# Deeper pipeline for the MLP blocks of a mixture of experts: another order on TensorE and two buffers for each intermediate

## What was changed

m_xT, m_z, m_hT and the PSUM banks of z and of its transpose are doubled; the second banks are those which the KAN loop uses later. One more block is in flight: a step now transposes the rows of block b+2, multiplies block b+1 by W1, transposes z of block b, and multiplies block b-1 by W2. The waits of the steps are moved accordingly, the gathers run one block further ahead (one more gather in each stage), and the semaphore m_y_free falls away, its wait being covered by m_rows_ready. The four expert numbers of a round come from a new table whose row ii holds them, instead of from position 2*ii of the old one. The number of rounds stays.

```diff
-LEAD = 4
+LEAD = 5
...
+    k.mlp_window = sb("mlp_window", [P, NS // 2, 4], I32)
...
+                by_pair = tab[:, 0].rearrange("p (i u) -> p i u", u=2)
+                nc.vector.tensor_copy(k.mlp_window[:, :, 0:2], by_pair)
+                nc.vector.tensor_copy(k.mlp_window[:, 0:NS // 2 - 1, 2:4], by_pair[:, 1:NS // 2])
...
-        m_xT = sb("m_xT", [P, P])
-        m_z = sb("m_z", [P, F])
-        m_hT = sb("m_hT", [P, FC, P])
+        m_xT = [sb(f"m_xT{u}", [P, P]) for u in range(2)]
+        m_z = [sb(f"m_z{u}", [P, F]) for u in range(2)]
+        m_hT = [sb(f"m_hT{u}", [P, FC, P]) for u in range(2)]
...
+        m_z_ps = [z_bank, m_z_bank]
+        m_zT_ps = [b[:].rearrange("p (c t) -> p c t", c=FC) for b in (znT_bank, m_zT_bank)]
...
+        def pair_experts(eng, ii):
+
+            window = k.mlp_window[0:1, bass.ds(ii, 1)].rearrange("p o u -> p (o u)")
+            return load_experts(nc, eng, window)
...
-                def m_round(i, ii, u, first):
-
-                    if not first:
-                        pool.wait_ge(m_stored[u], ii * 16)
-                    pool.sem_inc(m_y_free, 1)
-                    pool.wait_ge(m_turned, i + 2)
+                def m_round(i, u):
+
+                    pool.wait_ge(m_turned, i + 3)
                     pool.wait_ge(m_rows_ready, i + 1)
                     pool.sem_inc(noted, 1)
-                    m_gather(1 - u, m_rows[u][:, 0:1])
+                    m_gather(u, m_rows[u][:, 0:1])
                     pool.wait_ge(m_y_ready, i + 2)
                     pool.sem_inc(noted, 1)
                     m_scatter(u, m_rows[u][:, 1:2])
...
                 m_turn(0, 1)
+                pe.wait_ge(m_xT_ready, 1)
+                m_turn(1, 1)
                 pe.wait_ge(k.mlp_loaded[n], 16 * N_MLP)
                 pe.sem_inc(m_y_ready, 1)
-                by_w1(0, mlp_experts(pe, 1, 1)[0])
+                by_w1(1, mlp_experts(pe, 1, 1)[0])
                 turn(0)
                 with pe.Fori(0, pairs) as ii:
+                    e_pair = pair_experts(pe, ii)
                     for u in range(2):
                         i = 2 * ii + u
-                        if u == 0:
-                            e_pair = mlp_experts(pe, i, 4)
-                        m_turn(1 - u, ii + 1 + u)
-                        by_w2(i, e_pair[u])
-                        pe.wait_ge(m_z_ready, i + 1)
-                        for c in range(FC):
-                            last = nc.tensor.transpose(m_zT_ps[:, c], m_z[:, c * P:(c + 1) * P], k.ident[:])
-                        last.then_inc(m_zT_done, 1)
-                        by_w1(i + 1, e_pair[u + 2])
+                        pe.wait_ge(m_xT_ready, i + 2)
+                        m_turn(u, ii + 2)
+                        by_w1(u, e_pair[u + 2])
+                        turn_z(i + 1, 1 - u)
+                        by_w2(i, u, e_pair[u])
...
                     dve.wait_ge(m_y_done, blocks + 1)
-                    dve.wait_ge(m_y_free, blocks + 1)
+                    dve.wait_ge(m_rows_ready, blocks + 1)
...
-                nc.vector.memset(m_hT[:], 0.0).then_inc(m_cleared, 1)
-                dve.wait_ge(m_turned, 1)
-                nc.vector.tensor_copy(m_xT[:], m_xT_ps[:, 0:P]).then_inc(m_xT_ready, 1)
+                nc.vector.memset(m_hT[0][:], 0.0).then_inc(m_cleared, 1)
+                m_take_x(1, 1)
+                m_take_x(2, 0)
                 e_first = kan_experts(dve, 1, 2)
+                m_take_z(1, 1, mlp_experts(dve, 1, 1)[0])
                 affine0(0, e_first[0])
                 with dve.Fori(0, pairs) as ii:
-                    e_pair = mlp_experts(dve, 2 * ii, 4)
+                    e_pair = pair_experts(dve, ii)
                     for u in range(2):
                         i = 2 * ii + u
-                        dve.wait_ge(m_z_done, i + 1)
-                        nc.vector.tensor_tensor(m_z[:], m_z_ps[:], k.mlp_b1[:, bass.ds(e_pair[u + 1], 1)],
-                                                ALU.add).then_inc(m_z_ready, 1)
-                        dve.wait_ge(m_turned, i + 2)
-                        nc.vector.tensor_copy(m_xT[:], m_xT_ps[:, 0:P]).then_inc(m_xT_ready, 1)
+                        m_take_x(i + 3, 1 - u)
+                        m_take_z(i + 2, u, e_pair[u + 2])
                         m_take_y(i, u, e_pair[u])
```

More of the change, by code:

```diff
@@ L554, in moe_blocks @@
         m_x_in = [sb(f"m_x_in{u}", [P, C]) for u in range(2)]
-        m_xT = sb("m_xT", [P, P])
-        m_z = sb("m_z", [P, F])
-        m_hT = sb("m_hT", [P, FC, P])
+        m_xT = [sb(f"m_xT{u}", [P, P]) for u in range(2)]
+        m_z = [sb(f"m_z{u}", [P, F]) for u in range(2)]
+        m_hT = [sb(f"m_hT{u}", [P, FC, P]) for u in range(2)]
         m_y = [sb(f"m_y{u}", [P, C]) for u in range(2)]
         m_rows = [sb(f"m_rows{u}", [P, 2], I32) for u in range(2)]
-        m_xT_ps, m_z_ps, m_zT_bank, m_y_bank = bank("m_xT_ps"), bank("m_z_ps"), bank("m_zT_ps"), bank("m_y_ps")
-        m_zT_ps = m_zT_bank[:].rearrange("p (c t) -> p c t", c=FC)
+        m_xT_ps, m_z_bank, m_zT_bank, m_y_bank = bank("m_xT_ps"), bank("m_z_ps"), bank("m_zT_ps"), bank("m_y_ps")
         m_y_ps = m_y_bank[:, 0:C]
@@ L565, in moe_blocks @@
         m_z_done, m_z_ready, m_zT_done = sem("m_z_done"), sem("m_z_ready"), sem("m_zT_done")
-        m_hT_ready, m_y_done, m_y_ready, m_y_free = (sem("m_hT_ready"), sem("m_y_done"), sem("m_y_ready"),
-                                                     sem("m_y_free"))
+        m_hT_ready, m_y_done, m_y_ready = sem("m_hT_ready"), sem("m_y_done"), sem("m_y_ready")
         m_cleared, m_rows_ready = sem("m_cleared"), sem("m_rows_ready")
@@ L681, in _ @@
                 pool.sem_inc(y_free, 1)
-                pool.wait_ge(m_turned, 1)
-                m_gather(0, k.rows_of[:, 3, 0:1])
+                for b in range(2):
+                    pool.wait_ge(m_turned, b + 1)
+                    m_gather(b, k.rows_of[:, 3 + b, 0:1])
                 for u in range(2):
-                    m_round(u, 0, u, True)
+                    m_round(u, u)
                 pool.wait_ge(turned, 1)
@@ L689, in _ @@
                     for u in range(2):
-                        m_round(2 * ii + u, ii, u, False)
+                        m_round(2 * ii + u, u)
                 pool.wait_ge(turned, 2)
                 gather(rows_first[:, 2])
-                pool.wait_ge(m_stored[0], pairs * 16)
-                pool.sem_inc(m_y_free, 1)
                 pool.wait_ge(m_rows_ready, 2 * pairs + 1)
@@ L742, in _ @@
                 pool.wait_ge(m_loaded[0], pairs * 16 + 32)
-                pool.wait_ge(m_loaded[1], pairs * 16 + 16)
+                pool.wait_ge(m_loaded[1], pairs * 16 + 32)
                 pool.wait_ge(loaded, rounds * 16 + 64)
@@ L755, in m_turn, with by_w1, turn_z, by_w2 @@
                     nc.tensor.transpose(m_xT_ps[:, 0:P], m_x_in[u][:], k.ident[:]).then_inc(m_turned, 1)
-                def by_w1(block, e):
-                    pe.wait_ge(m_xT_ready, block + 1)
-                    nc.tensor.matmul(m_z_ps[:], m_xT[:], k.mlp_w1[:, bass.ds(e, 1)], start=True,
+                def by_w1(u, e):
+                    nc.tensor.matmul(m_z_ps[u][:], m_xT[u][:], k.mlp_w1[:, bass.ds(e, 1)], start=True,
                                      stop=True).then_inc(m_z_done, 1)
-                def by_w2(blocks, e):
-                    pe.wait_ge(m_hT_ready, blocks + 1)
-                    pe.wait_ge(m_y_ready, blocks + 1)
+                def turn_z(slot, u):
+                    pe.wait_ge(m_z_ready, slot)
                     for c in range(FC):
-                        last = nc.tensor.matmul(m_y_ps, m_hT[:, c], k.mlp_w2[:, bass.ds(e, 1), c],
+                        last = nc.tensor.transpose(m_zT_ps[u][:, c], m_z[u][:, c * P:(c + 1) * P], k.ident[:])
+                    last.then_inc(m_zT_done, 1)
+                def by_w2(slot, u, e):
+                    pe.wait_ge(m_hT_ready, slot + 1)
+                    pe.wait_ge(m_y_ready, slot + 1)
+                    for c in range(FC):
+                        last = nc.tensor.matmul(m_y_ps, m_hT[u][:, c], k.mlp_w2[:, bass.ds(e, 1), c],
                                                 start=(c == 0), stop=(c == FC - 1))
@@ L827, in _ @@
                 by_w0(0, e_first[0])
-                by_w2(2 * pairs, mlp_experts(pe, 2 * pairs, 1)[0])
+                by_w2(2 * pairs, 0, mlp_experts(pe, 2 * pairs, 1)[0])
                 turn_zn(0)
@@ L898, in m_take_y, with m_take_x, m_take_z @@
                     dve.wait_ge(m_y_done, blocks + 1)
-                    dve.wait_ge(m_y_free, blocks + 1)
+                    dve.wait_ge(m_rows_ready, blocks + 1)
                     nc.vector.tensor_tensor(m_y[u][:], m_y_ps, k.mlp_b2[:, bass.ds(e, 1)],
                                             ALU.add).then_inc(m_y_ready, 1)
-                nc.vector.memset(m_hT[:], 0.0).then_inc(m_cleared, 1)
-                dve.wait_ge(m_turned, 1)
```

(35 more changed lines are left out.)

## What the kernel has to compute

```python
x = x + 0.5 * moe(layernorm(x))
x = x + attention_block(layernorm(x))        # windowed attention and a gated FFN
x = x + 0.5 * moe(layernorm(x))              # the same expert weights again

def moe(x):                                  # x: 2048 tokens x 128, float32
    rw, sel = top_k(softmax(x @ gate_W), 2)  # 8 experts, 2 of them for each token
    rw = rw / rw.sum(-1)
    # experts 0 to 3, MLP: W1 is 128 x 512, W2 is 512 x 128
    mlp = gelu(x @ W1[e] + b1[e]) @ W2[e] + b2[e]
    # experts 4 to 7, KAN: 8 tanh grid functions, two layers (128 -> 256 -> 128)
    kan = spline(layernorm(spline(layernorm(x), W0[e])), W1k[e])
    return sum over the two experts of rw * expert(x)
```

## Baseline

| | us |
|---|---|
| median of 3 runs | 752.31 (751.89 to 752.34) |
| profiled execution | 753.84 |
| span of the profile | 752.1 |
| MLP loop of the first stage, first to last scatter | 76.91 to 127.96 |
| MLP loop of the second stage, first to last scatter | 541.63 to 598.20 |
| TensorE matmul busy | 589.1 (78% of the span) |
| VectorE busy | 475.5 (63%) |
| ScalarE busy | 269.6 (36%) |
| GpSimd busy | 248.7 (33%) |

### One profiled run, no edit

One profiled execution on the slowest core, in us unless ns is written; L12 is line 12 of the kernel. 1 busy time (PEld: TensorE's weight loads), 2 busy tenths in 40 slices (PEclk: granted clock), 3 DMA queues, 4 the chain that ended last, 5 costly groups with the idle time before them and its releaser, 6 DMA issues. The chain is left out here.

```text
span 752.1 us, 18475 instructions
## 1 busy us (share of the span) xinstructions
PE 589.1 (78%) x6147; PEld 481.9 (64%) x6148; DVE 475.5 (63%) x1184; ACT 269.6 (36%) x762; POOL 248.7 (33%) x313
## 2 busy tenths in 40 slices
PE   1974997999999828767799949951599799999970
PEld 1963666888888714546588835651376588888870
DVE  4792444787887759699323374559444477778764
ACT  1301322554554313820355512240222255445520
POOL 4002775343343334640000020120477524333420
PEclk9987999999999967886699988955699999999996
DMA  8994111000000040000000000089311100000005
GB/s 317 319 273 99 47 51 39 11 17 17 14 17 17 14 120 2 3 2 12 12 5 4 3 1 1 1 274 359 132 52 49 38 12 17 18 14 14 17 14 171
DMA packets 39232, 48.96 MB, mean 65 GB/s; under 512 B 7184, under 2 KB 31088, under 8 KB 37648
## 3 DMA queue, kind: packets, MB, share of 16 engines
q1 hardware_dynamic: 30032, 36.08, 14.9%
q0 software_dynamic: 4928, 10.10, 5.0%
q10 hardware_dynamic: 4224, 2.10, 0.9%
HBM read 38.05 MB, written 10.22 MB: 64 GB/s over the span
## 5 line engine op out<-in xcount | busy, mean ns | idle before, releaser
L990 ACT ACTIVATE k_tanh<-k_h1T 128x256 f32<-128x256 f32 x264 | 84.5, 402 | 144.6 <-DVE k_h1T L887 144.6
L790 PEld LDWEIGHTS k_y_ps<-kan_w,k_basis 128*128 128x128 f32 x1056 | 122.9, 192 | 7.2 <-issue 5.6
L790 PE MATMUL k_y_ps<-kan_w,k_basis 128*128 x1056 | 123.4, 275 | 5.1 <-DVE k_basis L863 5.1
L780 PE MATMUL k_z_ps<-kan_w,k_basis 128*128 x528 | 125.2, 391 | 0.0
L780 PEld LDWEIGHTS k_z_ps<-kan_w,k_basis 128*128 128x128 f32 x528 | 99.7, 194 | 16.1 <-issue 0.7
L863 DVE TENSOR_TENSOR k_basis<-k_tanh 128x512 f32<-128x512 f32 x132 | 85.7, 690 | 10.7 <-ACT k_tanh L990 10.7
L651 POOL DMA_INDIRECT y_rows<-k_y,k_rows_out x33 | 42.3, 1282 | 101.0 <-DVE k_y L894 98.8
L982 ACT ACTIVATE k_tanh<-k_h0T 128x128 f32<-128x128 f32 x264 | 55.9, 294 | 14.0 <-DVE k_h0T L851 13.9
L913 DVE TENSOR_TENSOR m_z<-m_z_ps,mlp_b 128x512 f32<-128x512 f32 x38 | 26.3, 692 | 40.8 <-PE m_z_ps L759 40.0
L1463 DVE TENSOR_REDUCE p_minus_max<-p_ps 128x6 f32<-128x960 f32 (+1 forms) x44 | 46.1, 1117 | 6.7 <-PE p_ps L1380 5.0
L1499 ACT ACTIVATE got<-p_ps 128x960 f32<-128x960 f32 (+1 forms) x44 | 39.2, 944 | 27.7 <-PE p_ps L1415 27.7
(11 more groups left out here) (240 smaller groups left out, 988.2 us busy)
## 6 DMA issues: line engine op xcount, KB each, us to landing
kan_w<-in_L_ffn_kan_sl_W_dram SPq DMA_DIRECT2D x16, 1024.0 KB, 9.9
x_rows<-got SPq DMA_DIRECT2D x4, 1024.0 KB, 10.5
mlp_w<-in_L_ffn_mlp_W_dram SPq DMA_DIRECT2D x2, 1024.0 KB, 8.1
mlp_w<-in_L_ffn_mlp_W_dram SPq DMA_DIRECT2D x8, 256.0 KB, 6.8
mlp_b<-in_L_ffn_mlp_b_dram SPq DMA_DIRECT2D x2, 1024.0 KB, 7.6
got<-y_rows SPq DMA_DIRECT2D x8, 256.0 KB, 4.8
got<-y_rows ACTq DMA_DIRECT2D x8, 256.0 KB, 5.3
s_cos<-in_cos_dram SPq DMA_DIRECT2D x2, 512.0 KB
```

The source lines that it names most:

```text
L780: last = nc.tensor.matmul(z_ps, basis0[:, g], k.kan_w0[:, bass.ds(e, 1), g], start=(g == 0), stop=(g == G - 1))
L790: last = nc.tensor.matmul(y_ps, basis1[:, g, c], k.kan_w1[:, bass.ds(e, 1), c, g], start=(g == 0 and c == 0), stop=(g == G - 1 and c == F2 ...
L990: ins = nc.scalar.activation(tanh1[:, g], h1T[:], ACT.Tanh, bias=float(-0.5 * GRID[g]), scale=0.5)
```

## Measured

Slower: a run takes 0.98% more time than it did.

The changed kernel takes 760.79 us (median of 9 runs, 758.34 to 762.45), against 753.68 us for the kernel before over all of its 10 runs beside it: a ratio of 1.0098, 95% interval 1.0082 to 1.0114. On 753.68 us that is 7.4 us slower.

The account below looks back on a forecast made before the run. GpSimd's two issues a block were to bound the MLP loops once TensorE sped up. Per loop 0.6 + 1.0 - 1.0 = 0.6 us gained, 1.2 for both: 752.3 - 1.2 = 751.1 us, range 748.8 to 755.0.

Parts of the forecast that it names:

- GpSimd's floor of 2.57 us a block: MLP loops: GpSimd issues one gather and one scatter per block back to back, 2.57 us from scatter to scatter.
- The late loads at a round's end go away when the sequencer can run ahead: TensorE in the MLP loops: without weight loads delayed 0.58 or 1.30 us, a block falls from 2.65 to about 2.3 us.
- So GpSimd sets the pace at 2.57 us and 0.6 us a loop are gained: MLP loops: TensorE falls below 2.57 us, so GpSimd's 15 blocks go from 2.605 to 2.57 us each, 0.6 us less.
- no operand is younger than a step: MLP loops: the stated reason why TensorE's sequencer can run ahead after the change; no separate size given.
- TensorE leaves the loop with up to 1.0 us more lead before GpSimd: End of each MLP loop: TensorE may be further ahead of GpSimd, counted as a gain of 1.0 us per loop.
- The fill costs 1.0 us a stage: Start of each MLP loop: second transpose precedes W1; z, KAN affine and eight tanh precede the first GELU; 1.0 us lost.
- The strongest way to the other side: Round's end after W2's short matmuls hides late loads less: 2.8 us a block, 38 blocks x 0.2 us, 760 us; slower 0.22.

## Review

### Why the prediction was wrong

The prediction was 751.1 us, with 748.8 to 755.0 as its range; the kernel took 760.8 us, 1.0098 times the kernel before (1.0082 to 1.0114).

**The main cause** is the place of W2 in the step, last instead of second, together with the squares of the first KAN block, which VectorE does only behind the last y of the loop. With W2 put back and those squares moved to ScalarE, and all the rest of the change kept, the ratio fell from 1.0100 to 0.9999. The cost arose in three places. GpSimd issues gather and scatter in a fixed order, one after the other. TensorE's transpose of a block's rows (the turn) waits for the gather, and the scatter for y. First, at the loop's start, the first y came 3.84 / 3.16 us after the turn that opens the first round (first / second stage) instead of 2.49 / 2.13, and the first four steps took 1.03 / 1.05 us more. Second, in the later steps there was no margin left. With W1 and the z transposes between turn and W2, y comes 2.70 us after the turn and no longer 1.5 to 1.8 us, so that GpSimd's scatter mostly starts 0.8 to 1.1 us after the end of y, and 0.8 us is what that hand-over takes by itself. A late turn then breaks GpSimd's beat, with idle times of 1.09 and 1.16 us in the first stage where 0.30 is the rule. Third, at the exit, VectorE's last y follows the last matmuls of the loop, and the squares that feed the KAN matmuls stand behind it. The order and the squares were undone each by itself and both together:

- With the old order of the step and all the new buffers, the 15 blocks of the first stage went from 40.43 to 38.54 us, 2.569 us each, with no break, and the loop as TensorE sees it became 2.3 and 1.2 us shorter. VectorE's last z then stood before the squares, so the exit (last turn to first KAN load) grew to 4.57 us a stage from the changed kernel's 3.74 and 3.78, and the ratio was 1.0064.
- With the squares on ScalarE and the new order, the first KAN load came 0.38 us after the KAN turn instead of 1.44, and the exits lost 2.2 us in both stages together; ratio 1.0048.
- With both edits the ratio was 0.9999 (0.9980 to 1.0018), beside 1.0100 for the changed kernel in the same rounds. So the buffers, the PSUM banks shared with the KAN loop, the new expert table and the extra gather cost nothing clear of the interval, 0.2% to either side or 1.4 us.

Point by point:

- *GpSimd's floor of 2.57 us a block.* Right, and with the old order of the step the kernel works at it: 2.569 us.
- *The late loads at a round's end go away when the sequencer can run ahead.* Right in the main. In the changed kernel the round opened at 107.16 us with no idle time, and with the scatters off GpSimd its steps were 2.32 and 2.43 us in turn, where the kernel before, altered likewise, still had steps of 2.79 and 3.44 us at the ends of rounds. The Trainium skill's page "Advanced Engine Details and Errata", section "Engine Queue Depths", gives TensorE a queue of 64 entries. The trace is in line with a deep queue: a step has 15 matmuls and as many weight loads, and with no operand younger than a step the loads at a round's end came without idle time wherever the gather had landed in time in the steps above.
- *So GpSimd sets the pace at 2.57 us and 0.6 us a loop are gained.* **This step failed.** It took "no operand is younger than a step" as enough, which holds for the hand-overs among TensorE, VectorE and ScalarE, and left out the one that goes round through GpSimd: gather to turn 2.54 us, turn to y 2.70 us, y to scatter 0.82 us at least. The changed order gave slack to all the others and took about 1 us from this one. GpSimd's beat was 2.695 us a block in the first stage. Between its third scatter and its last inside the loop it took 1.35 us more than before in the first stage (15 blocks) and 1.78 us more in the second (17 blocks), where 0.6 us less were forecast. With W2 put back the gain is there: the steps after the first four took 34.10 / 39.78 us, against 34.64 / 40.33 before.
- *TensorE leaves the loop with up to 1.0 us more lead before GpSimd.* The lead came, and was then **lost, which the prediction did not have**. The turn of the first KAN block came 0.81 / 0.72 us before GpSimd's last scatter in the loop in the kernel before and 1.79 / 1.89 us before it in the changed one, 0.98 / 1.17 us more. But the KAN matmuls behind it waited for VectorE's squares, and the first KAN load came 1.44 / 1.48 us after that turn instead of 0.51 / 0.46. Of the lead only 0.05 / 0.15 us were left.
- *The fill costs 1.0 us a stage.* **Too small.** Along GpSimd, on which the prediction counted, it is the time from the first turn to the third scatter: 12.82 / 12.90 us before and 14.88 / 14.53 us after, 2.06 / 1.63 us more. Of this 0.71 / 0.60 us lie before the turn that opens the first round, where a second transpose now precedes the first W1 (in the first stage W1 starts 1.65 us after the first turn; before it was 0.94). The other 1.35 / 1.03 us are the late first y, with W2 at the end of the step; the prediction counted what precedes the first GELU and not this.
- *The strongest way to the other side, 760 us by late loads that hide behind less after W2.* That the time came out there (760.8) is luck, for it was not by that mechanism: with the scatters off GpSimd, a step over a round's end, behind the short matmuls, took 2.43 us against 2.32 inside a round.

The terms add up. In the prediction's own terms, along GpSimd, fill, beat and lead cost 2.06 + 1.35 - 0.05 us in the first stage and 1.63 + 1.78 - 0.15 us in the second, 6.6 us in all, where 1.0 - 0.6 - 1.0 a stage were put down. Along TensorE the same 6.6 us are 0.7 + 1.5 + 1.2 and 0.6 + 1.4 + 1.2 us (fill, loop, exit). The spans differ by 6.3 us and the times by 7.4. The closeness is in part luck: outside these stretches the profiles of the six versions differ by up to 5.1 us.

VectorE at the exit of the first stage, changed kernel, is the clearest single view of the loss at the exit:

```profile
...
122.37 0.69 DVE L922 TENSOR_TENSOR m_z<-m_z_ps,mlp_b 128x512 f32<-128x512 f32 x1 [0.48 <-PE m_z_ps L764]
123.70 0.29 DVE L911 TENSOR_TENSOR m_y<-m_y_ps,mlp_b 128x128 f32<-128x128 f32 x1 [0.64 <-PE m_y_ps L779]
123.91 1.28 DVE L868 TENSOR_TENSOR k_basis<-k_tanh 128x512 f32<-128x512 f32 x2
...
```

The last z is taken at 122.37, then VectorE waits for the last W2; y at 123.70, the two squares from 123.91, and the first KAN load at 124.72 when the first square is done. In the kernel before, W2 was followed by the transposes and W1, and the squares, from 121.24 us, ran beside W1.

What stays open: why some turns come 3.3 to 3.6 us after the start of their gather and others 2.5 us. Such turns are in all versions (a turn at 115.37 us for a gather at 111.77 with the old order), so they aren't made by the change; only in the new order do they reach GpSimd's next scatter. The second stage's loop of the changed kernel took 52.8 us in one profile and 54.1 in the other. The difference lies in its first four steps (12.12 and 13.30 us; the later ones took 40.69 and 40.76), and goes with the granted TensorE clock, which rose from half to full speed 0.9 us after the turn that opens the first round in the one and 3.9 us after it in the other. In the kernel before it rose 1.4 us after that turn, so the comparison of 51.40 with 52.81 us is a fair one; by how much a late clock lengthens these steps was not tried by itself. The fill was read from the traces and not undone, and the 640.5 to 645.7 us outside the MLP stretches are not explained.

### What to carry to other kernels

When a loop is given more buffers, draw the loops that go through an in-order queue as well as the hand-overs between compute engines: here one GpSimd queue both feeds the step (gather) and drains it (scatter), so the length from input to output inside a step matters even when throughput doesn't depend on it. Keep what the draining queue waits for close behind what the feeding queue releases, and give the free places in the step to the parts with a step of slack. At the end of a loop, look at what the first work behind it needs, and on which engine it stands behind the last result.

### What the runs showed that wasn't expected

- From the end of VectorE's y to the start of GpSimd's scatter it never took less than 0.81 us in the steps followed here, also where GpSimd had been idle; 0.82 us is thus the price of that hand-over, not margin.
- With the scatters on SyncE, TensorE of the kernel before kept its steps of 2.23, 2.79, 2.23 and 3.44 us. The alternation of short and long ends of rounds does not come from GpSimd or from its DMAs.
- The second buffers by themselves were worth nothing in the time: with the old order and the exit mended the ratio is 0.9999. GpSimd ran without a break in the first stage (2.57 us a block), but its beat had been only 0.04 us a block slower before; the 0.5 to 0.7 us a stage won there in the later steps are about what the longer fill costs.
